# A four-layer graph network in one kernel: rare paths moved into the blocks behind them, degrees turned by VectorE, keys and values made first

**Profile.** How to read it: one execution, slowest core, us unless ns; L and a number is a source line. 1 busy time by engine, 2 the same in 40 slices (tenths; PEclk the granted TensorE clock), 3 DMA queues, 4 the chain that set the end, 5 groups by cost and what they waited for, 6 DMA issues and landing times. The chain is left out here.

```text
span 2537.9 us, 39348 instructions
## 1 busy us (share of the span) xinstructions
PE 2286.5 (90%) x13976; PEld 1857.7 (73%) x13976; DVE 1656.1 (65%) x3523; ACT 1247.9 (49%) x3186; POOL 762.7 (30%) x846
## 2 busy tenths in 40 slices
PE   4899999979999999888679889989999989985799
PEld 3799999955454545788568888889898889873444
DVE  4899999930000001799579989989999989983200
ACT  2799999930000000788235555555555555552400
POOL 2000000000000000000057777777777777750000
PEclk8899999979999999999889999998989999997799
DMA  4145434577788693755045455554545555440485
GB/s 100 40 130 156 142 111 138 154 232 268 235 314 285 239 315 115 130 106 115 19 145 165 138 165 145 158 164 138 164 138 165 144 158 165 139 132 27 169 305 184
DMA packets 449917, 409.34 MB, mean 161 GB/s; under 512 B 195434, under 2 KB 346964, under 8 KB 449706
## 3 DMA queue, kind: packets, MB, share of 16 engines
q1 hardware_dynamic: 406116, 299.56, 38.8%
q0 software_dynamic: 38432, 105.45, 14.1%
q10 hardware_dynamic: 5158, 1.61, 0.3%
HBM read 275.48 MB, written 110.58 MB: 152 GB/s over the span
## 5 line engine op out<-in xcount | busy, mean ns | idle before, releaser
L1588 POOL DMA_INDIRECT l_kv_rows<-rows_kv,src_i x784 | 741.9, 946 | 1014.7 <-POOLq L93 775.2
L1047 PE MATMUL psum<-l_dense_in,l_h_rows 128*128 128x512 f32 (+1 forms) x1050 | 419.5, 549 | 19.0 <-PEq L93 19.0
L1750 PE MATMUL psum<-w_onehot,w_lo_weighted 128*128 128x200 f32 (+5 forms) x1960 | 397.1, 351 | 9.5 <-DVE w_onehot L1660 9.5
L1750 PEld LDWEIGHTS psum<-w_onehot,w_lo_weighted 128*128 128x128 f32 x1960 | 353.1, 200 | 44.1 <-DVE w_onehot L1660 12.6
L715 PE MATMUL psum<-w_onehot,w_lo_weighted 128*128 128x200 f32 (+5 forms) x1960 | 376.7, 338 | 3.8 <-ACT w_lo_weighted L734 3.8
L1660 DVE TENSOR_SCALAR w_onehot<-psum,blk_key 128x200 f32<-128x200 f32 (+5 forms) x980 | 364.1, 414 | 0.0
L715 PEld LDWEIGHTS psum<-w_onehot,w_lo_weighted 128*128 128x128 f32 x1960 | 338.1, 192 | 24.5 <-DVE w_onehot L687 3.9
L1047 PEld LDWEIGHTS psum<-l_dense_in,l_h_rows 128*128 128x128 f32 x1050 | 182.2, 191 | 193.8 <-issue 193.8
L734 ACT ACTIVATE w_lo_weighted<-w_lo,blk_w 128x128 f32<-128x128 bf16 x980 | 310.7, 407 | 10.4 <-DVE w_lo L684 10.1
L1614 ACT ACTIVATE w_lo_weighted<-w_lo,blk_w 128x128 f32<-128x128 bf16 x980 | 307.4, 392 | 0.3 <-DVE w_lo L1654 0.3
L1089 DVE TENSOR_TENSOR l_layer_out<-psum,dinv_bcast 128x512 f32<-128x512 f32 (+1 forms) x21 | 13.1, 624 | 427.3 <-PE psum L1047 412.2
(11 more groups left out here) (275 smaller groups left out, 2671.7 us busy)
## 6 DMA issues: line engine op xcount, KB each, us to landing
l_dense_in<-dense_w SPq DMA_DIRECT2D x120, 1280.0 KB, 5.7
dense_w<-w_columns SPq DMA_DIRECT2D x26, 1600.0 KB
dense_w<-w_columns SPq DMA_DIRECT2D x12, 3200.0 KB
counts<-w_count_columns SPq DMA_DIRECT2D x25, 800.0 KB, 5.2
l_kv_rows<-rows_kv,src_i POOLq DMA_INDIRECT x784
l_q_window<-rows_q SPq DMA_DIRECT2D x196, 32.0 KB
rows_kv<-l_qkv_rows SPq DMA_DIRECT2D x5, 640.0 KB
l_dense_in<-dense_w SPq DMA_DIRECT2D x20, 132.5 KB
```

The source lines that it names most:

```text
L1047: last = nc.tensor.matmul(ps[i % 4][:, 0:w], HR[:, l % 2, h, :], RG[:, u % RING, h % HS, 0:w], start=(h == 0), stop=(h == NB - 1 and not o ...
L1588: pool.indirect_dma_start(out=KV[:, k, t, :], out_offset=None, in_=t_kv, in_offset=bass.IndirectOffsetOnAxis(ap=srcI[:, g, t:t + 1], axis= ...
L1750: last = nc.tensor.matmul(B_PS[j % 2][:, a:a + n], BLW[:, j % SL, t, :], BOH[:, j % SL, o:o + n], start=(t == 0), stop=(t == TB - 1), skip ...
```

**Timings so far.**

| | us |
|---|---|
| median of three runs | 2542.61 (2542.06 to 2545.05) |
| the profiled execution's own time | 2539.67 |
| its span | 2537.9 |
| build ends, layer 0's first matmul | 562.0 |
| layer 1's dense part | 1032.4 to 1228.1 |
| layer 2's loop, first to last gather | 1285.4 to 2267 |
| layer 2's end, first matmul | 2299.5 |
| layer 3, first matmul | 2372.7 |

**Task.**

```python
h = relu(layernorm(x)); x = x + L0(h)      # GCN, three times: dinv[row]*w*dinv[col]
h = relu(layernorm(x)); x = x + L1(h)      # attention, softmax over each node's edges
h = relu(layernorm(x)); x = x + L2(h)      # graph transformer
h = relu(layernorm(x)); x = x + L3(h)      # weighted sum over neighbours

# L0:  h = x @ W;  out = segment_sum(norm[:, None] * h[row], col) + b     (three of them)
# L1:  scores = exp(clip(leaky_relu(a . [h[src], h[dst]]), -2, 2))
#      out = segment_sum(h[dst] * (scores / denom[src])[:, None], src)
# L2:  Q, K, V = x @ Wq, x @ Wk, x @ Wv
#      score = exp(clip(sum(K[src] * Q[dst] / 4 * E, -1), -5, 5))
#      h = (segment_sum(V[src] * score) / segment_sum(score)) @ Wo + bo
#      then batchnorm, a two-step MLP with residual, batchnorm
# L3:  m = h[src] * (norm * exp(-lam * dt))[:, None];  out = segment_sum(m, dst)
```

**Patch.** Fourteen blocks become nine. Each general path is now five functions, one per engine, which the next block calls first; its clearing and resetting work moved inside `If(R > 1)`.

- The degrees: DVE multiplies `dinv_bcast` (all rows alike) by the identity, 128 x 3200, and sums each 128, in place of PE's 25 matmuls.
- The build's last store of dense_w has 64 columns, not 128; POOL clears 64 columns of a spare buffer and stores the padding early.
- Layer 1: bf16 zero; block 0 in parts of 4, 8 and 13 blocks, the last in 12, 8 and 5; copies of three blocks at once, four by DVE and four by ACT and two small ones by DVE; the division in seven pieces, PE's transposes following piece by piece.
- Layer 2: LayerNorm and products stand in the loop's block. Keys and values of all blocks first (256 wide), stored by five DMAs, then queries (128 wide), five DMAs. The rows lie where later w3_columns and the messages lie. POOL clears the accumulator (was DVE L1676), waits for the keys' and values' stores only, and gathers.
- The wait for dense_w3's stores moved from the loop's block to the end of layer 2's last block.

```diff
@@ first_rows, DVE
-                dve.wait_ge(turned, 1)
-                V.tensor_scalar(MASK[:], turn_bank[:, 0:NB], 0.0, None, ALU.is_gt).then_inc(steps, 1)
+                V.tensor_tensor(OWN, DINV[:].rearrange("p (b e) -> p b e", e=P), ident[:, None, :].to_broadcast([P, NB, P]), ALU.mult).then_inc(steps, 1)
+                dve.wait_ge(steps, 1)
+                V.tensor_reduce(SC[:], OWN, AX_X, ALU.add).then_inc(steps, 1)
...
@@ build, PE, POOL, SP
-                            if counting and j == NBK - 3:
-                                pe.wait_ge(d_ev, len(units) // TB)
-                                pe.wait_ge(d_set, 1)
-                                fr_turn(pe)
...
-                        pool.wait_ge(s_st[0], 16 * (len(spans) // 2))
-                        nc.gpsimd.memset(AS[:, 0, :, used:8 * BLK], 0.0).then_inc(s_zero, 1)
+                        nothing = HR[:, 1, :, 0:NP - NBK * BLK]
+                        nc.gpsimd.memset(nothing, 0.0).then_inc(s_zero, 1)
+                        pool.wait_ge(s_zero, 1)
+                        pool.dma_start(dense[:, :, NBK * BLK:NP], nothing).then_inc(s_none, 16)
...
-                            w = min(16 * BLK, NP - 16 * BLK * g)
+                            w = m * BLK
@@ layer 0's block
                 def _(sp):
+                    load_first(sp)
+                    g_sp(sp)
...
+                    g_pe(pe)
@@ layer 1
-                PARTS = [(0, 12), (12, 13)]
+                PARTS = {0: [(0, 4), (4, 8), (12, 13)], NB - 1: [(0, 12), (12, 8), (20, 5)]}
...
+                        act.wait_ge(d_o, len(steps))
+                        for k in range(4, 8):
+                            nc.scalar.copy(OACC[:, 3 * k:3 * k + 3, 0:D + 1], three(k)).then_inc(d_out, 1)
...
-                    V.tensor_tensor(OACC[:, :, 0:D], OACC[:, :, 0:D], den.to_broadcast([P, NB, D]), ALU.mult).then_inc(l1_n, 1)
+                    for b in range(0, NB, 4):
+                        m = min(4, NB - b)
+                        V.tensor_tensor(OACC[:, b:b + m, 0:D], OACC[:, b:b + m, 0:D], den[:, b:b + m, :].to_broadcast([P, m, D]), ALU.mult).then_inc(l1_n, 1)
@@ layer 2's loop block: SP, POOL, PE
+                        for b in FIVES:
+                            sp.wait_ge(q_ca, (b + 5) // 2)
+                            sp.wait_ge(q_cd, (b + 6) // 2)
+                            sp.dma_start(t_kv[b * P:(b + 5) * P, :].rearrange("(b p) d -> p b d", p=P), KVR[:, b:b + 5, :]).then_inc(q_kv, 16)
...
-                        sp.wait_ge(b_st[0], 16 * 13)
-                        sp.wait_ge(b_st[1], 16 * 12)
...
+                        nc.gpsimd.memset(ACZ[:], 0.0).then_inc(q_z, 1)
+                        pool.wait_ge(q_kv, 16 * len(FIVES))
...
+                        for i in range(2 * NB):
+                            b = i % NB
+                            if i >= 8:
+                                pe.wait_ge(q_ca if i % 2 else q_cd, (i - 8) // 2 + 1)
+                            part = wqkv[:, D:3 * D] if i < NB else wqkv[:, 0:D]
+                            nc.tensor.matmul(ps[i % 8][:, 0:rows(i)[1]], HT[:, b * P:(b + 1) * P], part, start=True, stop=True).then_inc(q_mm, 1)
...
+                        pe.wait_ge(q_ht, NCH)
                         turn(0)
```

More of the change, by code:

```diff
@@ L542, in gnn, with first_rows @@
             retire()
[L544 to L548 removed]
+        def first_rows(name, row_banks, banks_free):
+            steps, root, made, by_act, by_dve = (
+                sem(f"{name}_{s}") for s in ("steps", "root", "rows_made", "rows_by_act", "rows_by_dve"))
             n = len(CHUNKS)
[L551 to L554 removed]
+            OWN = HR[:, 1, :, :]
             def pe_rows(pe):
                 for c, (c0, w) in enumerate(CHUNKS):
[L558 to L559 removed]
                     if c == n - 3:
@@ L1179, in place, with three @@
                     return [(0, 3 * (D + 1), 0, 512 - 3 * (D + 1)), (1, 3 * (D + 1), 512 - 3 * (D + 1), D + 1)]
-                steps = [(b, *part) for b in range(NB) for part in PARTS]
+                def three(k):
+                    return ps[k][:, 0:3 * (D + 1)].rearrange("p (b d) -> p b d", d=D + 1)
+                steps = [(b, *part) for b in range(NB) for part in PARTS.get(b, [(0, 12), (12, 13)])]
+                upto = [sum(step[0] <= b for step in steps) for b in range(NB)]
                 with nc.Block() as block:
@@ L1520, in gnn @@
+            BAS = sb("w3_columns", [P, 2, NB, P])
+            b_st = [nc.alloc_semaphore(name=f"w3_stored{k}") for k in range(2)]
             with stage():
@@ new lines, in gnn, with four @@
+            G1KV = sb("l2r_rows_gathered", [P, 4, TILES, 2 * D])
+            SL, SU = 4, 2
+            NI4 = NG // SL
+            def four(name):
+                return [sem(f"{name}{k}") for k in range(SL)]
+            s_idx, s_g, s_q, s_oh, s_fin = (four(f"l2r_{s}") for s in ("index", "gathered", "qwin", "onehot", "summed"))
+            s_pt, s_oht, s_qg, s_pr, s_ex, s_msg, s_ev, s_evz = (
+                pair(f"l2r_{s}") for s in ("transposed", "onehot_t", "q_gathered", "score", "exp", "msg", "added", "z_added"))
@@ L1966, in gnn @@
+            live.extend(b_st)
+            TMP, JUNK = (G1KV.rearrange("p k t d -> p (k t d)")[:, i * NP:(i + 1) * NP] for i in range(2))
             ZC, ZX = sb("l2_z_rows", [P, NB, HEADS]), sb("l2_z_rows_wide", [P, NB, D])
@@ L2137, in gnn @@
             retire()
-        general("gen_w3", A_w3, True, False)
         with stage():
```

1173 lines of the change are left out of this document (594 added, 579 removed).

**After the run.**

| | before | after |
|---|---|---|
| median, us | 2543.31 (2542.06 to 2545.05, 4 runs) | 2508.08 (2506.69 to 2509.82, 4 runs) |
| profiled execution, its span | 2539.67, 2537.9 | 2508.24, 2506.5 |

The account below looks back on a forecast made before the run. Idle time at block boundaries and PE's jumps, with POOL's gathers pacing layer 2's loop, were taken as the bound. Six terms summed to 34.8 us, from 2542.61 to 2507.8 us; range 2500 to 2520.

Parts of the forecast that it names:

- Term 1: Build to layer 0: earlier last dense store, second PE jump's stall and block end gone; 12.3 us gained.
- Terms 2 and 3: Layer 1: dense part with its steps and copies, 3.4 us gained; then general path and division, 3.0 us gained.
- term 2: Layer 1's dense part: shorter tail and copies shared by DVE and ACT; 3.4 us gained.
- Term 4: Start of layer 2's loop: keys and values first, ninth gather earlier; 8.6 us gained, bounds 6.5 and 9.5.
- Term 5: Loop's end to layer 2's end: store wait and block end gone, jump slowed beside store; 7.0 us gained.
- D: Layer 2's loop: POOL's gathers lose pace, 0.045 us each eating the whole gain; slower than before; chance 0.03.
- C: Layer 2's loop: DVE or a buffer late, loop start's gain shrinks to 3 us; 2513.4 us; chance 0.06.

Follow-up runs that it names:

- the late store: The changed kernel, with SP issuing the last but one store of the second dense matrix only when the last gather has landed: 2505.98 us, ratio 0.984.

**Why the prediction was right or wrong.**

**Term 1** held in its mechanism: store, packets and both jumps. The first jump was 0.4 us dearer than forecast, which makes most of the 0.7 that are missing; that the store landed 0.5 later than forecast was made up by a shorter way to the first jump (542.91 for 542.8). That the second is short where the target lies in the same piece was right in the changed kernel, but the places I counted were not: 30 products more left it at 0.24, and 25 narrow ones, here and in the build, brought back 5.90. Of the 7.7 us that layer 0 lost with them, the second jump was 5.7 and the place of the turn 2.8, less 0.7 for a cheaper first jump.

**Terms 2 and 3** held, 3.81 and 3.38. DVE starts dividing 2.07 us sooner (2.1 forecast), so the stand at its own jump, which the forecast kept, is still there (4.87 us of idle time ahead of L1472). Layer 1 as before gave back 2.9 us in the copies, which is term 2's main part.

**Term 4 was the mis-sized one**: 6.46 for 8.6, just under its bound of 6.5. The step that failed is "in the old coordinates the block starts as before up to 1257.35". From the normalization's start to the first product it took 15.29 us for 11.72. What follows gained 10.03 where 9.1 were forecast, as group 1 waited for nothing. The forecast had priced the zeros, at 0.5, and the clock of these products not at all. The traces say this much: L174 took 5.61 where PE had stood 1.05 to 1.82 us ahead of it (four profiles, before among them), 7.30 to 7.31 where it had stood 2.41 to 2.73 (nine), and 8.27 at 3.55 (one). In the changed kernel the stand is longer because DVE adds only behind its seven divisions, and ends 1.6 us behind PE's last transpose (1.1 before; 0.7 with layer 1 as before, where L174 took 5.62). But where L174 ran at full clock in a changed kernel, L178 took 8.5 to 9.3, so 14.4 to 16.0 us come out in every case. What brings the later stretch of half clock forward into L178 stays open: it began at 1237.2 in the changed kernel, 3.3 us into L178, and before at 1256.4, at its end. Taking away the zeros, or filling PE's idle time in either place, did not put it back.

**Term 5 went past its bound**: 10.66 for 7.0 (bound 7.9). The wait is worth 5.9, where 6.8 were forecast. Between the two kernels the stretch ahead of the jump shrank by 6.5 us, the jump by 3.4 and what is behind it by 0.8. What failed is "the fetch now runs beside the store's packets": the jump didn't wait for a fetch. It took 0.44 instead of 3.83 plus 0.9. Of 14 profiles, nine have 0.35 to 0.44 there, before 3.83 and four 4.57 to 6.10. In the changed kernel a 16 KB piece of instructions was moved at 2259.58, 8 us ahead of the jump; in the two with the same instructions on PE and a jump of 4.6 to 4.8, none moved in the 25 us ahead of it, and one moved inside it. This holds throughout: each of the 49 jumps of PE of over 3 us in the 14 profiles has a 16 KB piece moved while it lasts, and none of the 100 others, of 0.18 to 0.44 us, has one. So a jump is short where its target has been fetched. Why it hadn't been in those two stays open: four profiles with the same instructions on PE have it, one of them with both edits of those two.

**What no term had**: the loop's tail, -4.79. The forecast's D and C looked for a loss at the gathers' pace, which held (-0.33 in 970 us). The loss sits at the last group only, and 3.2 us of it are the store's packets beside the last gather, as the late store shows. The remaining 1.6 stands in what follows the last rows, and has no cause shown. From the last rows' use to ACT's last fill it takes 14.3 us before, 16.0 in the changed kernel and 14.3 to 16.8 in the others; with the late store it takes 14.3, 14.4, 14.6 and 16.8, so the store doesn't set it.

Terms 4 and 5, the loop and its tail together: forecast 15.6, measured 12.0. The rest of the way to 2508.08 is the distance of the two profiled executions from their medians, which the forecast had taken as the same for both.

**What to carry to other kernels.**

Where a boundary between stages costs 15 to 20 us, list what is left of it when the barrier goes: the jump over an unused path, the wait moved out, the transfers in flight; here that sum held to 3.4 us of 34.8 in the profiles, with larger errors in the terms that partly cancelled, and the order of products at the loop's start was worth 5.8 alone. A 1.6 MB store next to the last small gather that everybody waits for cost 3 us here when it was issued 0.4 to 1.2 us ahead of it, and nothing 0.4 us behind it, so it can pay to tie it to that gather; look also at what the next jump then costs. Short stands of PE had a second price here, half clock in what followed; moving a stage moves these stretches onto other work, and a stand that is filled may only shift them.

**What the runs showed of the hardware that was not expected.**

- A taken jump of PE cost 0.2 us, 0.4, 3.4 to 4.8 or 5.8 to 7.3, by whether its target had been fetched, and in part by what else moved: with layer 0's loads beside it the first jump took 6.4 to 7.3, but behind the loop, each time beside one store, 4.57 and 4.79 in two kernels and 6.06 and 6.10 in two others. The same instruction stream of PE had 0.44 in four profiles and 4.57 and 4.79 in two others; they differ in waits on other engines. The Trainium skill (Runtime: NRT & Kernel Launch, Instruction fetch mechanics) has a stall only for a target outside the two pages in reach; the 49 long jumps with a piece moved inside them agree with that; no run shows what decides whether the piece was there before.
- PE can also stand in straight code: 2.44 us inside L174 of layer 3, beside loads at 362 GB/s and a 16 KB piece of instructions moved as it began (one profile).
- An fp32 clearing of 128 x 6400 by POOL (5.44 us) held a DVE instruction on 100 numbers for 5.45 us; DVE's scaling out of psum beside the same clearing kept its 0.48.
